# A two-layer transformer on one core: weights split on GpSimd in other stages, variances on column quadrants, band items at other steps

**Trace summary.** The page is one execution under the profiler, slowest core; times in us unless marked ns, Lnnn a source line. Parts: engine busy times, 40 slices in busy tenths (PEclk is TensorE's granted clock), DMA queues, the critical chain, the costliest instruction groups (busy, mean ns, idle before and its releaser), DMA issues. The chain is left out here.

```text
span 4173.8 us, 90504 instructions
## 1 busy us (share of the span) xinstructions
PE 3523.6 (84%) x30380; PEld 2239.3 (54%) x30380; DVE 2729.2 (65%) x5190; ACT 2081.0 (50%) x3040; POOL 826.1 (20%) x497
## 2 busy tenths in 40 slices
PE   7589999999999999999974659986978972899990
PEld 4244444444444444444441348855766642799990
DVE  6578788887878888787862634453326763457773
ACT  6266666666666666666640222222225531346661
POOL 0423222222322222232220000000000000523436
PEclk9599999999999999999996679998999995999995
DMA  6411111111111111111115020100000003236654
GB/s 215 131 56 38 27 33 40 30 37 40 37 28 33 40 29 38 40 38 28 33 44 166 0 68 23 27 0 21 0 26 1 1 0 105 97 125 226 231 197 125
DMA packets 188843, 258.29 MB, mean 62 GB/s; under 512 B 72186, under 2 KB 147930, under 8 KB 182618
## 3 DMA queue, kind: packets, MB, share of 16 engines
q1 hardware_dynamic: 170989, 174.17, 14.2%
q0 software_dynamic: 17376, 78.13, 5.3%
HBM read 196.73 MB, written 68.29 MB: 63 GB/s over the span
## 5 line engine op out<-in xcount | busy, mean ns | idle before, releaser
L842 DVE TENSOR_TENSOR att_kmax<-att_kmax,ring 128x512 f32<-128x512 f32 x1980 | 1302.0, 683 | 194.4 <-PE ring L504 181.5
L714 ACT ACTIVATE att_prob<-score 128x1024 f32<-128x1024 f32 x1024 | 1038.0, 1024 | 581.3 <-DVE score L870 361.4
L504 PE MATMUL ring<-att_q,att_k 96*128 96x512 bf16 (+3 forms) x2508 | 773.7, 360 | 47.0 <-DVE att_kmax L842 26.9
L504 PE MATMUL score<-att_q,att_k 128*128 128x512 bf16 (+3 forms) x2434 | 629.3, 353 | 45.6 <-issue 29.2
L602 PE MATMUL oacc<-att_prob,att_v 128*32 128x256 f32 (+1 forms) x8704 | 559.2, 377 | 0.0
L504 PEld LDWEIGHTS ring<-att_q,att_k 96*128 96x128 bf16 x2508 | 234.6, 98 | 470.9 <-DVE att_kmax L842 238.3
L602 PEld LDWEIGHTS oacc<-att_prob,att_v 128*32 128x32 f32 x8704 | 266.8, 109 | 273.3 <-issue 172.4
L767 POOL PARTITION_ALL_REDUCE att_allmax<-att_kmax x66 | 214.2, 3245 | 987.8 <-DVE att_kmax L842 981.9
L1985 POOL DMA_INDIRECT slots<-moe_xtok,places x64 | 64.1, 1002 | 1426.3 <-ACT moe_xtok L2172 1407.1
L504 PEld LDWEIGHTS score<-att_q,att_k 128*128 128x128 bf16 x2434 | 218.3, 101 | 212.2 <-ACT att_prob L714 47.5
L824 DVE TENSOR_TENSOR ring<-ring,att_band 128x147 f32<-128x147 f32 (+2 forms) x726 | 206.7, 285 | 150.0 <-PE ring L504 119.9
(11 more groups left out here) (268 smaller groups left out, 6457.7 us busy)
## 6 DMA issues: line engine op xcount, KB each, us to landing
att_qband<-q_parts SPq DMA_DIRECT2D x216, 64.0 KB, 2.2
att_q<-q_parts SPq DMA_DIRECT2D x216, 64.0 KB, 2.2
att_k<-k_late SPq DMA_DIRECT2D x216, 64.0 KB, 2.2
att_k<-k_early SPq DMA_DIRECT2D x216, 64.0 KB, 2.2
slots<-in_blank SPq DMA_DIRECT2D x1, 9984.0 KB, 33.8
moe_xg<-slots SPq DMA_DIRECT2D x39, 256.0 KB, 2.9
results<-moe_y SPq DMA_DIRECT2D x39, 256.0 KB, 2.2
ffn_wb<-router_rows SPq DMA_DIRECT2D x64, 128.0 KB, 3.3
```

Of the source, the lines that this page charges most:

```text
L504: mm = nc.tensor.matmul(out[:, c - a:d - a], k[early][u][0:rows, kt * P:(kt + 1) * P], q[u][0:rows, c:d], start=True, stop=True)
L714: nc.scalar.activation(prob[f % NPROB][:], score[f % 2][:], ACT.Exp, scale=0.25).then_inc(exp_done, 1)
L842: nc.vector.tensor_tensor(here, here, acc[:], ALU.max).then_inc(again_read, 1)
```

**Timings so far.**

| | us |
|---|---|
| median of 3 runs (4,172.15 to 4,180.11) | 4,175.95 |
| the profiled execution: its own time | 4,175.81 |
| its span in the profile | 4,173.8 |
| PE busy | 3,523.6 (84%) |
| DVE busy | 2,729.2 (65%) |
| ACT busy | 2,081.0 (50%) |
| POOL busy | 826.1 (20%) |
| layer norm 0, first to last instruction of VectorE | 2,300.65 to 2,355.53 |
| first routing, its last instruction on VectorE | 2,407.52 |
| first expert layer, its split of x on VectorE | 2,438.51 |

**Computes.**

```python
def _layernorm(x, axis=-1, eps=1e-05):
    m = jnp.mean(x, axis=axis, keepdims=True)
    v = jnp.var(x, axis=axis, keepdims=True)
    return (x - m) / jnp.sqrt(v + eps)

# layer 0: softmax attention, 16 heads of 16, with relative keys and values in a band of 20
attn = softmax((q @ k.T + q . rel_k[idx]) / sqrt(16));  out = attn @ v + attn . rel_v[idx]
# then a low-rank expert layer: 8 experts of rank 64, the router keeps the top 2 weights mw
t = einsum('bsh,ehr->bser', x, w1) * mw[..., None]
out = gelu(einsum('bser,erf->bsf', t, w2)) @ lin2_w + lin2_b
# layer 1: linear attention, 16 heads of 64, k and q through elu + 1
out = (q @ (k.T @ v)) / (q @ k.sum(-2) + 1e-6) @ Wout + bout
# then 8 gated experts of 512 (top 2 of a router) and a shared one
```

**Patch.** Eleven band items of an even head go to the steps 1, 3, 5, 7, 9, 19, 21, 23, 25, 27 and 29 of its 32 (before: every odd step from 1 to 21); the value items stay at 1, 3, 5 and 7.

The weights of the low-rank experts are loaded and split by SyncE and GpSimd in the routing stage before them, those of the keys in the second layer norm, and those of the queries in the keys stage. The fill of `slots` also moves into the keys stage.

A layer norm works in two groups of four chunks. Four variances go to four quadrants of 32 rows of one bank, so that one root and one reciprocal serve four chunks, and a product with a matrix of ones in one row of each quadrant (`pick`) spreads each back over 128 partitions.

```diff
+ITEM_STEPS = [1, 3, 5, 7, 9, 19, 21, 23, 25, 27, 29]
...
         for s in range(STEPS):
-            item = todo[s // 2] if s % 2 and s // 2 < len(todo) else None
+            steps_of = [n for n in ITEM_STEPS if n < 8] if u % 2 else ITEM_STEPS
+            item = todo[steps_of.index(s)] if s in steps_of else None
...
-def layer_norm(nc, stage, x, out=None):
+def layer_norm(nc, stage, x, jobs=()):
...
+                def variances(g):
+                    pe.wait_ge(sq_rdy, (g + 1) * GQ + ONE)
+                    for k in range(EK2):
+                        for i in range(GQ):
+                            mm = nc.tensor.matmul(var[g][i * QR:(i + 1) * QR, :], mean_of[:, 0:QR], sq[i][:, k, :],
+                                                  start=(k == 0), stop=(k == 1), skip_group_check=True)
+                    mm.then_inc(var_rdy, 1)
+
+                def spread_chunk(n):
+                    pe.wait_ge(rs_rdy, n // GQ + 1 + ONE)
+                    if n >= 3:
+                        pe.wait_ge(x_rdy, n - 2 + ONE)
+                    nc.tensor.matmul(spread[n % 3][:], pick[:, n % GQ, :], rs[n // GQ][:], start=True,
+                                     stop=True).then_inc(spread_rdy, 1)
...
+                for n in range(GQ):
+                    mean_of_chunk(n)
+                variances(0)
+                for n in range(GQ, 2 * GQ):
+                    mean_of_chunk(n)
+                pe.wait_ge(picked, 1 + GQ + ONE)
+                for n in range(GQ):
+                    spread_chunk(n)
+                variances(1)
+                for n in range(GQ, 2 * GQ):
+                    spread_chunk(n)
...
+                for n in range(GQ):
+                    deviations(n)
+                reciprocals(0)
+                for n in range(GQ, 2 * GQ):
+                    deviations(n)
+                for n in range(GQ):
+                    scale(n)
+                reciprocals(1)
+                for n in range(GQ, 2 * GQ):
+                    scale(n)
...
+class SplitAhead:
...
+    def load(self, sp):
+        for i, (src, _, _) in enumerate(self.jobs):
+            sp.dma_start(self.view(i), src).then_inc(self.weights_in[i], 16)
+
+    def split(self, nc, pool):
+        for i, (_, hi, lo) in enumerate(self.jobs):
...
+            pool.wait_ge(self.weights_in[i], 16 + ONE)
+            nc.gpsimd.tensor_copy(hi[:], self.view(i)).then_inc(self.high_made, 1)
+            pool.wait_ge(self.high_made, i + 1 + ONE)
+            nc.gpsimd.tensor_tensor(lo[:], self.view(i), hi[:].bitcast(F32), ALU.subtract).then_inc(self.low_made, 1)
...
-        load_split(nc, "ffn0w", [(t["w1"].rearrange("(k p) n -> p k n", p=P), *w1),
...
-        load_split(nc, "lkw", [(t["wkv"].rearrange("(k p) n -> p k n", p=P), *w)])
...
+            @block.sync
+            def _(sp):
+                ahead.load(sp)
+
+                sp.dma_start(slots, t["blank"]).then_inc(filled, 16)
+                sp.wait_ge(filled, 16 + ONE)
...
-        load_split(nc, "law", [(t["wq1"].rearrange("(k p) n -> p k n", p=P), *wq)])
...
-                sp.dma_start(slots, t["blank"]).then_inc(filled, 16)
...
-                pool.wait_ge(filled, 16 + ONE)
...
+            route(nc, "route0", t, x, weight, False, jobs=[(by_rows("w1"), *w1), (by_rows("w2"), *w2), (by_rows("w3"), *w3)])
...
+                layer_norm(nc, "ln1", x, [(by_rows("wkv"), *wkv)])
+                linear_keys(nc, t, x, wkv, kv, ks, [(by_rows("wq1"), *wq)], slots)
+            linear_attention(nc, t, x, wq, kv, ks)
```

More of the change, by code:

```diff
@@ L1008, in _ @@
                         mm.then_inc(out_rdy, 1)
-def layer_norm(nc, stage, x, out=None):
+def layer_norm(nc, stage, x, jobs=()):
     with ExitStack() as ctx:
         m = Names(nc, ctx, stage)
+        GQ = 4
+        NG = NCH // GQ
+        QR = P // GQ
         mean_of = m.sb("mean_of", [P, P])
+        pick = m.sb("pick", [P, GQ, P])
         eps = m.sb("eps", [P, 1])
[L1018 to L1025, removed]
+        dev = [m.sb(f"dev{i}", [P, EK2, CH]) for i in range(2 * GQ)]
+        sq = [m.sb(f"sq{i}", [P, EK2, CH]) for i in range(GQ)]
+        sd = m.sb("sd", [P, CH])
+        rs = [m.sb(f"rs{i}", [P, CH]) for i in range(NG)]
+        mean = [m.ps(f"mean{i}", [P, CH]) for i in range(3)]
+        var = [m.ps(f"var{i}", [P, CH]) for i in range(NG)]
+        spread = [m.ps(f"spread{i}", [P, CH]) for i in range(3)]
+        ready, picked, mean_rdy, dev_rdy, sq_rdy, var_rdy, sd_rdy, rs_rdy, spread_rdy, x_rdy = (
+            m.sem(n) for n in ("ready", "picked", "mean", "dev", "sq", "var", "sd", "rs", "spread", "x"))
+        ahead = SplitAhead(m, jobs)
         m.sem.start()
@@ L1033, in mean_of_chunk @@
                 def mean_of_chunk(n):
-                    if n >= 2:
-                        pe.wait_ge(dev_rdy, n - 1 + ONE)
+                    if n >= 3:
+                        pe.wait_ge(dev_rdy, n - 2 + ONE)
                     for k in range(EK2):
-                        mm = nc.tensor.matmul(mean[n % 2][:], mean_of[:], chunk(n)[:, k], start=(k == 0), stop=(k == 1))
+                        mm = nc.tensor.matmul(mean[n % 3][:], mean_of[:], chunk(n)[:, k], start=(k == 0), stop=(k == 1))
@@ L1039, in mean_of_chunk @@
                     mm.then_inc(mean_rdy, 1)
-                pe.wait_ge(ready, 2 + ONE)
[L1041 to L1052, removed]
+                def variances(g):
[5 more added lines that the diff above has]
+                    mm.then_inc(var_rdy, 1)
@@ new lines, in spread_chunk @@
+                def spread_chunk(n):
+                    pe.wait_ge(rs_rdy, n // GQ + 1 + ONE)
+                    if n >= 3:
+                        pe.wait_ge(x_rdy, n - 2 + ONE)
+                    nc.tensor.matmul(spread[n % 3][:], pick[:, n % GQ, :], rs[n // GQ][:], start=True,
+                                     stop=True).then_inc(spread_rdy, 1)
+                pe.wait_ge(ready, 2 + ONE)
+                for n in range(GQ):
+                    mean_of_chunk(n)
+                variances(0)
@@ new lines, in _ @@
+                for n in range(GQ, 2 * GQ):
[9 more added lines that the diff above has]
+                ahead.load(sp)
+            @block.gpsimd
+            def _(pool):
+                nc.gpsimd.memset(pick[:], 0.0).then_inc(picked, 1)
+                for i in range(GQ):
+                    pool.wait_ge(picked, i + 1 + ONE)
+                    nc.gpsimd.memset(pick[i * QR:i * QR + 1, i, :], 1.0).then_inc(picked, 1)
+                pool.wait_ge(picked, 1 + GQ + ONE)
+                ahead.split(nc, pool)
@@ L1060, in deviations, with reciprocals, scale @@
                     dve.wait_ge(mean_rdy, n + 1 + ONE)
[L1061 to L1065, removed]
+                    nc.vector.tensor_tensor(dev[n][:], chunk(n), mean[n % 3][:].unsqueeze(1).to_broadcast([P, EK2, CH]),
                                             ALU.subtract).then_inc(dev_rdy, 1)
[L1067 to L1077, removed]
-                                            ALU.mult).then_inc(x_rdy, 1)
+                def reciprocals(g):
+                    dve.wait_ge(sd_rdy, g + 1 + ONE)
+                    nc.vector.reciprocal(rs[g][:], sd[:]).then_inc(rs_rdy, 1)
+                def scale(n):
+                    dve.wait_ge(spread_rdy, n + 1 + ONE)
+                    dve.wait_ge(dev_rdy, n + 1 + ONE)
+                    nc.vector.tensor_tensor(chunk(n), dev[n][:], spread[n % 3][:].unsqueeze(1).to_broadcast([P, EK2, CH]),
+                                            ALU.mult).then_inc(x_rdy, 1)
+                for n in range(GQ):
[8 more added lines that the diff above has]
+                    scale(n)
             @block.scalar
@@ L1083, in squares, with roots, route @@
                     act.wait_ge(dev_rdy, n + 1 + ONE)
-                    if n >= 2:
-                        act.wait_ge(var_rdy, n - 1 + ONE)
-                    nc.scalar.activation(sq[n % 2][:], dev[n % 2][:], ACT.Square).then_inc(sq_rdy, 1)
-                act.wait_ge(ready, 2 + ONE)
[L1089 to L1106, removed]
+                    if n >= GQ:
+                        act.wait_ge(var_rdy, 1 + ONE)
+                    nc.scalar.activation(sq[n % GQ][:], dev[n][:], ACT.Square).then_inc(sq_rdy, 1)
+                def roots(g):
+                    act.wait_ge(var_rdy, g + 1 + ONE)
+                    if g:
+                        act.wait_ge(rs_rdy, g + ONE)
+                    nc.scalar.activation(sd[:], var[g][:], ACT.Sqrt, bias=eps[:]).then_inc(sd_rdy, 1)
+                act.wait_ge(ready, 2 + ONE)
+                for n in range(GQ):
+                    squares(n)
+                roots(0)
+                for n in range(GQ, 2 * GQ):
+                    squares(n)
+                roots(1)
 NEXP = 8
 TILES = T // P
-def route(nc, stage, t, x, weight, normalise, picks=None):
+def route(nc, stage, t, x, weight, normalise, picks=None, jobs=()):
     with ExitStack() as ctx:
@@ L1254, in product3, with __init__, view @@
```

(67 more changed lines are left out.)

**Outcome.** Faster: a run takes 3.3% less time than it did.

| | us |
|---|---|
| median of 4 runs after (4,032.54 to 4,045.45) | 4,041.0 |
| median of 4 runs before, with them | 4,175.36 |
| ratio, 95% interval | 0.9674 (0.9662 to 0.9686) |
| the profiled execution after: its own time, its span | 4,039.79, 4,037.9 |

The kernel is 134 us faster; 138 us were forecast (4,038 us, range 4,005 to 4,080). The two profiled spans differ by 135.9 us. The positions of the same instructions in both traces say where it lies. A negative number is a gain.

A forecast was written before the change was run, and what follows sets the result against it. Stages run one after the other between barriers, each bounded by its own longest chain. Gains of 28 us (attention), 35 (norms), 47 (weight stages) and 28 (slots) sum to 138 us: 4,038 us, range 4,005 to 4,080.

The forecast's parts named there:

- The 52 us of the routing hide: First routing: GpSimd's split of the first stage's weights with the copies, estimated at 29 us, is hidden by its 52 us.
- I put a norm at 42 us, 35 us gained over three: Layer norms: two reciprocals instead of eight, but in a longer chain, take each from 54 to 42 us; 35 us gained.
- 64 times about 0.45 us, 28 us gained: Attention: four band items of each of 16 heads move to diagonal-window steps where TensorE has slack; 28 us gained.
- The next ones start 20, 17 and 10 us earlier: Weight stages: without the stages where ScalarE and VectorE only split weights, the following stages start earlier; 47 us gained.
- "28 us" for the fill: Expert stage: its first weights wait behind the 10 MB fill of slots; issuing it during the keys gains 28 us.
- The way to slower: GpSimd's splits: at 22 ns an element and operation instead of 2, they stick out about 155 us; 4,195 us; slower 0.02.
- the attention term: Attention, about 2,000 us: moving band items to steps with a diagonal window was to gain 28 us.

**Why the prediction was right, and which of its terms were not.**

The forecast was 4,038 us, the median 4,041.0 us, so size and direction were right. That it came within 3 us is luck: two of its terms were wrong by over 10 us, the routing to the slower and the norms to the faster side, and nearly cancelled, and so did two smaller errors, in the band items and at the start. The main cause of the 134 us is work off the critical path in four places, each read from its own stage: weight stages removed (47.6 us, of which the routing gave 16.2 back), three shorter norms (46.8 us), the fill out of the way of the experts' weights (29.7 us) and cheaper band items (21.4 us between the two traces). Alone on the kernel before, the fill gained 31 us, the norms 42 us and the items 22 us. The moved weights were not run alone; the 39 us that are left of the 134 fit the weight stages less what the routing gave back (31 us) and 7 us at the start.

**"The 52 us of the routing hide" GpSimd's split: this step failed.** The first expert layer's weights were split on GpSimd beside the first routing, and the prediction compared only durations, 29 us of GpSimd beside 52 us of routing. GpSimd was busy even less, 22.2 us (32.7 us from first to last, with a gap of 10.2). But the routing grew from 52.0 to 68.2 us: three instructions of VectorE that take 0.19 us elsewhere took 3.10, 8.09 and 4.37 us and ended with the GpSimd instruction that ran beside them. With the split in a stage of its own again the routing took 52.7 us, and the kernel 4,044.5 us. With the same split in the layer norm before, neither stage was disturbed (38.7 and 52.4 us), and the kernel took 4,024.3 us. With GpSimd's instructions cut to 512 elements none of these took over 1.28 us. It is a wait for the whole instruction of the other engine. VectorE's arithmetic with two operands in SBUF waited in this way; the routing's first addition, with one in PSUM, ran at 0.19 us beside GpSimd, and the norm's were undisturbed as well. One operand in SBUF is no safe sign: the reductions and reciprocals did not wait, but the conversion of the indices took 0.68 us instead of 0.18. The Trainium skill, page "SBUF — State Buffer", section "Who interferes with whom", states that an instruction of VectorE with two SBUF inputs contends with a GpSimd instruction that reads SBUF, and that the later one fully blocks until the first is done. The traces agree, with the 3.10, 8.09 and 4.37 us. The step should have listed the operands of the routing's instructions beside GpSimd's durations.

**"I put a norm at 42 us, 35 us gained over three": too small.** Two reciprocals in place of eight were to shorten a norm from 54 to 42 us. The norms took 40.1, 37.2 and 37.2 us and gained 46.8 us; the mis-sized term is the norm, by 2 us in the first and 5 in each of the others. The forecast took TensorE as partly at 1.2 GHz, and its granted clock was 0.84, 0.91 and 0.91 of 2.4 GHz in the three, above the 0.78, 0.80 and 0.87 of before. The new norm's length goes with that clock: over the fifteen of five kernels it was 40.1 to 40.3 us at 0.84 and 0.85, 38.7 to 39.2 at 0.87, 37.2 to 37.4 at 0.91 and 35.7 at 0.95, with or without weights on GpSimd. With the new norm alone on the kernel before, the three took 40.3, 38.7 and 39.0 us.

**"64 times about 0.45 us, 28 us gained": right in kind, too large by 4 to 7 us.** Four band items of each of 16 heads moved from steps without a window, which TensorE limits, to steps with one, where VectorE does. The times that the prediction names give less than its 0.45 us: an item costs 3.84 less 2.84, 1.0 us, without a window and 3.99 less 3.39, 0.6 us, with one, which is 0.4 us or 26 us for 64. An item does cost less where VectorE sets the pace: four cost 1.9 us a head beside windows, and had cost 4.0 us without. But the eleventh item has 192 columns instead of 512, and moving it let a full one take its place at step 21, which cost 0.6 us; the prediction had nothing for that. That makes 1.5 us a head and 24 us; the part alone measured 22 us, and in the traces attention behind its start took 1,940 us on the mean of three kernels with the old steps and 1,916 us on that of five with the new ones (21.4 us between the kernel before and the changed one alone).

**"The next ones start 20, 17 and 10 us earlier": right.** With the three stages gone that only load and split weights, the way from the stage ahead of each to the one behind it is 20.4, 16.6 and 10.6 us shorter.

**"28 us" for the fill: right.** With the fill of `slots` issued in the keys stage, the expert stage's first split came 29.7 us sooner behind the routing, and its wait fell from 40.01 to 10.00 us. The keys stage did not pay for the 10 MB beside it: with the fill alone moved it took, with the way to the next stage, 279.9 us instead of 280.2.

**The way to slower did not come.** It needed 22 ns an element and operation from GpSimd. Its rounding took 0.88 ns (3.60 us for 4,096) and its subtraction 2.15 ns (8.80 us), on 128 partitions about what it takes on one (2.13 us for 1,024). The 155 us that the prediction adds for this case count one operation an element: 158 us less the routing's 52, and 90 less the norm's 42. With rounding and subtraction both at 22 ns it would have been about 400 us.

**Not in the sum: 7 us at the start.** GpSimd's first maximum over partitions starts at 189.96 us instead of 196.61 in the changed kernel (see below), and attention's first at 242.97 instead of 249.97. The forecast did not have these 7 us, and they about made up for the error in the attention term.

**What to carry to other kernels.**

Work given to an idle GpSimd is not free where VectorE's instructions beside it read both operands from SBUF, or convert a tensor there: put it under a stage whose VectorE work reads PSUM, as the norm here (the kernel took 4,024.3 us instead of 4,041.0), and look for short instructions of VectorE that end exactly with one of GpSimd's. Cutting GpSimd's instructions shortens the single wait but not much the sum (the routing took 62.9 us instead of 68.2). A transfer of many megabytes that no one waits for belongs where the queue is empty, ahead of the stage whose small loads would stand behind it. When many partitions hold the same value, as the variances here, a reciprocal's time is that of its columns, so packing four chunks in the partitions of one cut eight reciprocals of 3.35 us to two, even with a product to spread them again.

**What the runs showed of the hardware that was not expected.**

GpSimd stands still for 5.6 to 10.7 us at some changes of its kind of instruction, with nothing in the profile to wait for. In the kernel before, its first addition comes 7.24 us after it could, and the first maximum over partitions 5.91 us after that:

```profile
180.09 1.85 POOL L770 MEMSET att_v<- 128x1024 f32 x2
189.18 1.52 POOL L784 TENSOR_TENSOR att_v<-att_vraw,rvb 128x256 f32<-128x256 f32 x2 [7.24 <-issue]
196.61 3.24 POOL L767 PARTITION_ALL_REDUCE att_allmax<-att_kmax  x1 [5.91 <-issue]
```

In the changed kernel the same three:

```profile
180.53 1.85 POOL L772 MEMSET att_v<- 128x1024 f32 x2
182.69 1.54 POOL L786 TENSOR_TENSOR att_v<-att_vraw,rvb 128x256 f32<-128x256 f32 x2 [0.30 <-POOL att_v L772]
189.96 3.24 POOL L769 PARTITION_ALL_REDUCE att_allmax<-att_kmax  x1 [5.74 <-issue]
```

The first gap is gone, and a gap of 10.22 us stands before the first subtraction in the routing instead (8.87 us where the split lies in the norm, 10.67 with the pieces, and 7.04 in layer norm 1 where the low-rank weights have a stage of their own). The early addition was seen in all four kernels whose GpSimd splits weights, and the late one (a gap of 6.9 to 7.4 us) in all four that have none there, so it goes with that part of the change; why the first gap is gone was not tried. The Trainium skill, page "GPSIMD Engine Reference", section "Instruction dispatch", puts about 6 us on the first call of freshly loaded GpSimd code, with no instruction in the profile; the 5.6 to 6.0 us before the maximum in the eight traces agree with it in size. That they are such a first call, or that the gaps of 7 to 11 us are the same thing, was not shown.

VectorE and GpSimd also met in the keys stage, and there each waited for the other:

```profile
2764.46 1.89 POOL L1322 CAST wq_hi<-lk_ahead 128x2048 fp32r<-128x2048 f32 x1 [23.83 <-DMA lk_ahead<-in_wq]
2765.14 2.29 DVE L1587 TENSOR_TENSOR lk_xl<-x,lk_xh 128x1024 fp32r<-128x1024 f32 x1 [2.76 <-ACT lk_xh L1564]
2766.43 5.42 POOL L1324 TENSOR_TENSOR wq_lo<-lk_ahead,wq_hi 128x2048 fp32r<-128x2048 f32 x1
```

The split of x, with both operands in SBUF, took 2.29 us instead of 1.23 beside GpSimd's rounding, and GpSimd's subtraction behind it took 5.42 us, where one of the same size took 4.54 in the routing. The stage is 0.9 us longer than before, but that this wait is the reason was not shown: with the low-rank weights split in the norm the same instruction took 2.37 us, and the stage 265.9 us, as long as before.
